# A two-layer decoder on one core: where the first batch's cross attention and feed-forward steps are issued

### What does this kernel compute?

```python
# layer 0: attention, sampled cross attention, mixture of 8 experts (top 2)
x = x + L0_ffn(layernorm(x))
# layer 1
x = x + L1_attn(layernorm(x))          # linear attention, silu(q), silu(k), rotated
x = x + L1_xattn(layernorm(x), ctx)    # softmax(q k / sqrt(8), causal mask) v, 16 heads
x = x + L1_ffn(layernorm(x))

def fp4_quant_dequant(x):              # blocks of 16
    scale = max(max(abs(x_block)) / 6, 1e-12)
    return GRID[searchsorted(MID, abs(x / scale))] * sign(x) * scale

def L1_ffn(x):
    gate = fp4_linear(x, w_gate); y = fp4_linear(x, w_up)   # 128 -> 352
    return fp4_linear(silu(gate) * y, w_down)               # 352 -> 128
```

### What does the change do?

The first batch's steps get explicit places. Its steps 0 to 42 (the linear attention and the cross attention up to the 13th group's scores) are issued in slots 10 to 56 of the second batch's experts. Steps 43 to 52 come together ahead of the second batch's step 2, steps 53 to 58 ahead of steps 3 to 8, and the feed-forward from step 59, one step each, ahead of steps 9 to 51. The feed-forward is cut into single steps: one quantising operation per step and array, five steps from one hidden tile to the next, so the tail has 102 steps and not 77. The second batch's cross attention uses banks 0 to 3 (two for scores, one for transposed probabilities, one for results, where it had three, two and two). The operations computed are the same.

```diff
--- before.py
+++ after.py
@@ -292,8 +292,9 @@
 
 
 
-        PREPARE, SETTLE, READY, TAIL = 10, 29, 18, 77
-        EARLY, LATE = 30, 29
+        PREPARE, SETTLE, READY = 10, 29, 18
+        QUANT, HIDDEN = 59, 71
+        TAIL = QUANT + 43
         OUT_SLOT = 2 * FC
         TILE_SLOT = OUT_SLOT + NT
         SLOTS_MOE = TILE_SLOT + 3 * TILES
@@ -306,9 +307,9 @@
             return (4 * b + 3, 3, 3, tail_banks(b)[3], tail_banks(b)[3])[layer]
 
 
-        S_BANKS = ((4, 5), (0, 1, 2))
-        PT_BANKS = ((6,), (3, 4))
-        Y_BANKS = ((7,), (5, 6))
+        S_BANKS = ((4, 5), (0, 1))
+        PT_BANKS = ((6,), (2,))
+        Y_BANKS = ((7,), (3,))
         GU_BANKS = (((4, 5),), ((0, 1), (2, 3)))
         HT_BANKS = ((6,), (4, 5))
         DOWN_BANKS = ((7,), (6, 7))
@@ -318,14 +319,16 @@
         U_BANKS = ((4, 5), (2,))
         XG_BANK = (6, 3)
 
+        EARLY_AT = [10, 10, 18] + [18 + (k - 2) * 25 // 27 for k in range(3, 30)] + [k + 14 for k in range(30, 43)]
+        LATE_AT = [2] * 10 + [3, 4, 5, 6, 7, 8] + [k - 50 for k in range(QUANT, TAIL)]
+
         def early_steps(s):
 
-            w, span = max(0, s - TILE_SLOT + 2), SLOTS_MOE - TILE_SLOT + 2
-            return range(w * EARLY // span, (max(0, s - TILE_SLOT + 3)) * EARLY // span)
+            return [k for k in range(len(EARLY_AT)) if EARLY_AT[k] == s]
 
         def late_steps(k):
 
-            return range(*(min(TAIL, EARLY + j * (TAIL - EARLY) // LATE) for j in (k, k + 1)))
+            return [len(EARLY_AT) + i for i in range(len(LATE_AT)) if LATE_AT[i] == k]
 
         def by_tanh(b, i):
 
@@ -598,7 +601,7 @@
                 beside_samples(n, prepare, settle)
             for k in range(len(SETTLE_HALF), SETTLE):
                 settle(1, k)
-            for k in range(EARLY):
+            for k in range(len(EARLY_AT)):
                 tail(0, k)
             for k in range(TAIL):
                 for j in late_steps(k):
@@ -777,8 +780,8 @@
                 elif k == 54:
                     act.wait_ge(e_yturn, b + 1)
                     evacuate(yT[:, b, :], bank[S_BANKS[b][0]]).then_inc(e_yT, 1)
-                elif k in (62, 65):
-                    h = (62, 65).index(k)
+                elif k in (QUANT + 11, QUANT + 16):
+                    h = (QUANT + 11, QUANT + 16).index(k)
                     half = slice(2 * P * h, 2 * P * h + 2 * P)
                     act.wait_ge(f_xturn, 2 * b + h + 1)
                     evacuate(xT[:, b, half], bank[XT_BANK[b]][:, half]).then_inc(f_xT, 1)
@@ -795,18 +798,15 @@
                         if n >= 2:
                             act.wait_ge(e_yh, n - 1)
                         evacuate(probT[:, n % 2, :], bank[PT_BANKS[b][j % len(PT_BANKS[b])]][0:C, :]).then_inc(e_pts, 1)
-                if k >= 63:
-                    c = k - 63
-                    if c % 2 == 1 and c // 2 < NT:
-                        u = b * NT + c // 2
+                for t in range(NT):
+                    u = b * NT + t
+                    if k == HIDDEN + 5 * t + 1:
                         act.wait_ge(f_gu, u + 1)
                         if u >= 2:
                             act.wait_ge(f_h, u - 1)
-                        gb = GU_BANKS[b][(c // 2) % len(GU_BANKS[b])][0]
+                        gb = GU_BANKS[b][t % len(GU_BANKS[b])][0]
                         act.activation(sg[:, u % 2, :], bank[gb][:, 0:FI], ACT.Silu).then_inc(f_silu, 1)
-                    if c % 2 == 1 and 0 <= (c - 5) // 2 < NT:
-                        t = (c - 5) // 2
-                        u = b * NT + t
+                    if k == HIDDEN + 5 * t + 13:
                         act.wait_ge(f_hturn, u + 1)
                         if u >= 2:
                             act.wait_ge(f_y, u - 1)
@@ -1266,36 +1266,22 @@
                     dve.wait_ge(e_y, b + 1)
                     residual(b, bank[S_BANKS[b][1]])
                     norm_stats(b)
-                elif k == 59:
-
-                    for o in range(5):
-                        quantise_x(b, 0, o)
-                    for o in range(5):
-                        quantise_x(b, 0, 5 + o)
-                        quantise_x(b, 1, o)
-                elif k == 60:
-                    for o in range(5, 10):
-                        quantise_x(b, 1, o)
-                if k >= 63:
-                    c = k - 63
-                    if c % 2 == 1 and c // 2 < NT:
-                        t = c // 2
-                        u = b * NT + t
+                if 0 <= k - QUANT < 10:
+                    quantise_x(b, 0, k - QUANT)
+                if 5 <= k - QUANT < 15:
+                    quantise_x(b, 1, k - QUANT - 5)
+                for t in range(NT):
+                    u, o = b * NT + t, k - HIDDEN - 5 * t - 2
+                    if o == 0:
                         dve.wait_ge(f_silu, u + 1)
                         ub = GU_BANKS[b][t % len(GU_BANKS[b])][1]
                         dve.tensor_tensor(hf[:, u % 2, :], sg[:, u % 2, :], bank[ub][:, 0:FI],
                                           ALU.mult).then_inc(f_h, 1)
                         dve.wait_ge(f_h, u + 1)
-                    if c % 2 == 1 and c // 2 <= NT:
-
-                        t = c // 2
-                        for o in range(5):
-                            if t >= 1:
-                                quantise_hidden(b, t - 1, 5 + o)
-                            if t < NT:
-                                quantise_hidden(b, t, o)
-                    if c % 2 == 1 and 0 <= (c - 7) // 2 < NT:
-                        finish(b, (c - 7) // 2)
+                    if 0 <= o < 10:
+                        quantise_hidden(b, t, o)
+                    elif o == 13:
+                        finish(b, t)
 
             def soften(b, j):
 
@@ -1741,20 +1727,19 @@
                 elif k == 55:
                     pe.wait_ge(e_yT, b + 1)
                     out_proj(bank[S_BANKS[b][1]], b, ew[:, 3 * D:4 * D], row("ep", D), e_y)
-                elif k in (61, 64):
-                    h = (61, 64).index(k)
+                elif k in (QUANT + 10, QUANT + 15):
+                    h = (QUANT + 10, QUANT + 15).index(k)
                     pe.wait_ge(f_xq, 2 * b + h + 1)
                     for t in (2 * h, 2 * h + 1):
                         ins = pe.transpose(bank[XT_BANK[b]][:, t * P:t * P + P], xq[:, t, :], ident[:])
                     ins.then_inc(f_xturn, 1)
-                if k >= 63:
-                    c = k - 63
-                    if c % 2 == 0 and c // 2 < NT:
-                        gate_up(b, c // 2)
-                    if c % 2 == 0 and 0 <= (c - 4) // 2 < NT:
-                        turn_hidden(b, (c - 4) // 2)
-                    if c % 2 == 0 and 0 <= (c - 6) // 2 < NT:
-                        down(b, (c - 6) // 2)
+                for t in range(NT):
+                    if k == HIDDEN + 5 * t:
+                        gate_up(b, t)
+                    elif k == HIDDEN + 5 * t + 12:
+                        turn_hidden(b, t)
+                    elif k == HIDDEN + 5 * t + 14:
+                        down(b, t)
 
             def kvu(b, t):
                 with_bias(bank[tail_banks(b)[(1 + t) % 4]][:, 0:3 * D], xT[:, b, t * P:t * P + P],
```

### What does the profiler show before the change?

The page is one execution under the profiler, slowest core; times in us unless marked ns, Lnnn a source line. Parts: engine busy times, 40 slices in busy tenths (PEclk is TensorE's granted clock), DMA queues, the critical chain, the costliest instruction groups (busy, mean ns, idle before and its releaser), DMA issues.

```text
span 522.6 us, 9528 instructions
## 1 busy us (share of the span) xinstructions
PE 399.3 (76%) x3795; PEld 327.1 (63%) x3795; DVE 301.8 (58%) x731; ACT 143.0 (27%) x287; POOL 95.0 (18%) x95
## 2 busy tenths in 40 slices
PE   6987966586566887895799993699786377998265
PEld 3656866576525787873779882586585245697135
DVE  6478899979873479512423442632213986552685
ACT  1221232232131242330233231222830112353031
POOL 5141022406073024005001205000001100000000
PEclk8887555555569889899799998556657575898575
DMA  8708354432065169419146701000000000000000
GB/s 248 225 8 220 121 175 149 146 122 97 3 230 180 66 227 305 138 50 348 61 161 223 251 26 41 0 1 0 0 2 0 1 0 17 5 1 1 1 0 20
DMA packets 25911, 50.56 MB, mean 97 GB/s; under 512 B 3226, under 2 KB 17786, under 8 KB 25868
## 3 DMA queue, kind: packets, MB, share of 16 engines
q1 hardware_dynamic: 24844, 47.87, 28.7%
q0 software_dynamic: 1024, 2.10, 1.2%
HBM read 44.29 MB, written 5.67 MB: 96 GB/s over the span
## 4 chain that ended last, share of the span: by engine, by line
PE 47%; DVE 28%; issue 12%; POOL 6%; DMA 3%; ACT 3%; SPq 1%; POOLq 0%; DVEq 0%; ACTq 0%
PE psum L1379 40%; PE psum L1787 4%; DMA xSlot<-xD 2%; DVE shared L1023 2%; DVE scratch L1034 2%; DVE stats L859 2%; DVE scratch L1032 1%; POOL xD L566 1%; DVE xn L871 1%; POOL rstd L504 1%; POOL yGot L578 1%; POOL shared L557 1%; DVE qamax L904 1%; DVE hidden L1178 1%; DVE scratch L919 1%
## 5 line engine op out<-in xcount | busy, mean ns | idle before, releaser
L1379 PE MATMUL psum<-shared 78*128 78x32 bf16 (+2 forms) x2142 | 113.6, 209 | 44.3 <-DVE shared L1023 29.1
L1379 PEld LDWEIGHTS psum<-shared 78*128 78x128 bf16 (+1 forms) x2142 | 92.4, 118 | 51.4 <-issue 32.9
L1379 PE MATMUL psum<-xgT,wR 128*128 128x128 f32 x480 | 65.7, 294 | 2.2 <-ACT xgT L611 1.6
L1379 PEld LDWEIGHTS psum<-xgT,wR 128*128 128x128 f32 x480 | 62.6, 210 | 3.1 <-issue 2.1
L1178 DVE TENSOR_TENSOR hidden<-gSilu,psum 128x512 f32<-128x512 f32 x37 | 25.4, 686 | 66.3 <-PE psum L1379 64.7
L611 ACT ACTIVATE shared<-psum 77x512 f32<-77x512 f32 (+3 forms) x68 | 28.5, 448 | 64.5 <-PE psum L1379 43.5
L1379 PEld LDWEIGHTS psum<-ve,shared 77*128 77x128 f32 x256 | 41.9, 249 | 0.0
L1379 PE MATMUL psum<-ve,shared 77*128 77x9 f32 x256 | 40.4, 288 | 0.0
L503 POOL TENSOR_SCALAR varEps<-moments 128x4 f32<-128x4 f32 x14 | 3.8, 271 | 198.6 <-DVE moments L862 198.6
L659 ACT COPY shared<-psum 128x320 f32<-128x320 f32 x32 | 23.1, 724 | 54.2 <-DVE scratch L1032 54.2
L1379 PE MATMUL psum<-wR,hidden 128*128 128x128 f32 x240 | 32.6, 279 | 3.6 <-DVE hidden L1178 2.6
(11 more groups left out here) (235 smaller groups left out, 589.5 us busy)
## 6 DMA issues: line engine op xcount, KB each, us to landing
wR<-in_wE SPq DMA_DIRECT2D x30, 768.0 KB, 4.4
shared<-placesD SPq DMA_DIRECT2D x32, 400.0 KB, 3.7
xD<-ySlot SPq DMA_DIRECT2D x2, 960.0 KB, 9.2
yD<-ySlot SPq DMA_DIRECT2D x30, 64.0 KB, 4.0
xSlot<-xD SPq DMA_DIRECT2D x6, 256.0 KB, 4.2
wS<-in_wS SPq DMA_DIRECT2D x1, 768.0 KB
x<-in_x SPq DMA_DIRECT2D x2, 256.0 KB, 3.1
out<-x SPq DMA_DIRECT2D x8, 64.0 KB, 1.6
```

Of the source, the lines that this page charges most:

```text
L1379: return pe.matmul(o, lhsT, rhs, start=start, stop=stop)
```

### How long did it take before?

| what | value |
|---|---|
| median of 3 runs | 529.43 us (526.63 to 530.47) |
| profiled execution: own time, span | 524.44 us, 522.6 us |
| TensorE (PE) busy | 399.3 us (76%) |
| VectorE (DVE) busy | 301.8 us (58%) |
| ScalarE (ACT) busy | 143.0 us (27%) |
| GpSimd (POOL) busy | 95.0 us (18%) |
| mean granted TensorE clock | 0.741 |

### What did the forecast say?

Successive bounds were TensorE in the second batch's experts, the wait for gathered rows, TensorE at half clock, then VectorE; 347 + 55 + 50 + 42.6 = 495 us of span, some 7 us more timed: 502 us, range 486 to 520.

### What happened to the run time?

Slower: a run takes 4.3% more time than it did.

The changed kernel takes 547.12 us (median of 4 runs, 541.21 to 548.17), the kernel before 528.87 us in the runs beside it: ratio 1.0433, 95% interval 1.0362 to 1.0505, slower. The profiled execution took 548.17 us with a span of 546.3 us. TensorE's granted clock differs between executions of one kernel, so ratios compare the faster executions of each kernel, and the one slower execution that was profiled (535.35 us, with the cross attention out of the experts' slots) is read for times only where its clock is at 1.00.

A forecast was written before the change was run, and what follows sets the result against it.

The forecast's parts named there:

- The experts' stage grows by 18.5 us: Second batch's experts: about 10 of 16 cross-attention groups move under them, adding 10 x 1.85 = 18.5 us at full clock.
- The other groups fill the wait for the gathered rows: Behind the experts: the other 6 groups, 11 us, fill the wait for gathered rows, which arrive near 345 us.
- The linear attention takes 55 us without a cross attention in its way: Second batch's linear attention, from near 347 us: estimated 55 us with single quantising steps beside it, 118 us before.
- The second batch's cross attention takes 50 us: Second batch's cross attention with the rest of the first batch's feed-forward and fewer PSUM banks: 50 us, 35 us before.
- What follows is unchanged: From behind the second batch's cross attention, 480 us, to the end: 42.6 us, unchanged.
- Timed runs lie some 7 us above the profiled span: Whole kernel: some 7 us added to the 495 us span to give the timed 502 us.
- The strongest way to a slower kernel: Last two shared stages: lock step, program-order waits, TensorE at half clock, 75 us each, about 540 us; slower chance 0.06.

### Why was the prediction wrong?

The prediction was 502 us, faster; measured were 547.12 us against 528.87 us before. The main cause is that TensorE waited for ScalarE in both stages that got new work. The cross attention's transposed probabilities have one PSUM bank, the next transposition waits until ScalarE has copied the last one out, and ScalarE comes to that copy behind Silus and Exps that now alternate and load a table of 1.28 us at each change. The waits cost time themselves (13.3 us between 312 and 383 us) and then TensorE's clock, from 1.00 to 0.50. With a second bank for the first batch alone the kernel took 521.82 us (0.992 of the kernel before in the runs beside it, where the change stands at 1.043), with the one alternating Silu of the feed-forward made from Tanh alone 529.14 us (1.010), and with both 506.22 us (0.966). Both together took 41.7 us off the span, more than the 23.7 us by which the change had lengthened it.

- **"The experts' stage grows by 18.5 us": the term that failed first.** It was priced as TensorE's work at full clock in a stage that TensorE fills. From its first to its last tile the stage grew by 42.1 us, from 54.5 to 96.7 us. With the second bank it took 84.4 us, 12.2 less: that much was waiting and lost clock. Another 11.4 us came from squeezing the linear attention into fewer slots: with no cross attention in the slots the stage took 65.9 us with the squeeze and 54.5 us without it. Each engine works in program order, so a step that needs VectorE's norm right after it was begun left TensorE idle for 2.7 to 3.5 us. What remains of the 42.1 us is 18.5 us, the work as priced; each of these figures is from one execution, and an agreement this close is in part luck. The prediction counted work and no waits.
- **"The other groups fill the wait for the gathered rows": right in kind, too short.** From the last tile to the added rows took 30.6 us and not 17.4 us, with the last groups at half clock and 0.83 us of waiting for ScalarE in three of them. With the second bank it took 20.7 us.
- **"The linear attention takes 55 us without a cross attention in its way": right.** It took 48.1 us, where the stage took 118.4 us before. These 70 us are the gain that the change is worth, and they came, 7 us more than forecast.
- **"The second batch's cross attention takes 50 us": mis-sized.** The prediction set 50 us where the stage without its output projection took 35 us before. With the projection, which took some 6 us before, this is 56 us; it took 75.7 us against 41.5. The prediction had bounded the stage by its time at full and at half clock, 35 and 66 us, and taken the middle. The clock was at full speed from 436 us until a wait of 1.21 us behind the two table loads, and at half speed for the 50 us that followed, with TensorE busy for 47.7 of them. Without these loads the stage took 59.3 us, near what was forecast. In all five traces with the loads the clock fell behind this wait, in both without them it held for some 20 us more; in three of the five it came back before the stage's end, with stages of 69.0 to 71.8 us.
- **"What follows is unchanged": nearly.** From the residual to the end took 39.7 us and not 36.3 us. No run shows why.
- **"Timed runs lie some 7 us above the profiled span": did not hold.** The median of the changed kernel lies 0.8 us above the profiled span. An execution's own time lay 1.8 us above its span before and 1.9 us after; the rest of the 7 us was that the execution profiled before, with 524.44 us, was a quick one. This made the forecast higher and so hid some 5 us of the miss.
- **The strongest way to a slower kernel** was named as engines waiting in program order with TensorE at half clock and two stages of 75 us, at 540 us (a sum to which the 7 us were not added), with a chance of 0.06. That is the kind of thing that happened, and the second batch's cross attention did take 75.7 us; but the linear attention, the other stage named, ran well with 48.1 us, and the experts' stage, where most was lost, was left at its 18.5 us.

With both repairs the kernel came within 5 us of the 502 us. Errors that cancel are a part of that: the rows were added at 360.3 and not 345 us, and the linear attention took 46.5 and not 55 us.

That the early part lost most of the time agrees with a run that leaves the first batch's cross attention out of the experts' slots, issues it in one piece behind them and gives the linear attention its old slots back: 0.984 of the time before (0.971 to 0.997), with the feed-forward in single steps as in the change.

The Trainium skill, "ScalarE: Activation LUTs", section "Table sets: the hidden batching unit", says to group activations by table set rather than by function, and that Exp and Tanh share a set. The trace agrees: no load stands between Tanh and Exp where Tanh made the Silu, and two of 1.28 us stand around each Silu between Exps. The Trainium skill, "TensorE: Matmul & The Clock Gate", section "A second HAM failure mode: psum-queue depth-cycling", tells of short idle gaps from the turn of PSUM banks that make the clock swing. The trace agrees: beside the experts the granted clock was 0.88 from 339 to 352.3 us with one bank and 1.00 there with two.

What stays open: without the table loads the second batch's cross attention still took 59.3 us against 41.5 us before. How much of that is the feed-forward's work, how much the smaller number of banks and how much the clock that falls near its end was not separated, and whether a second bank for its transposed probabilities would hold the clock was not tried.

### What carries over to other kernels?

When work is moved under an engine that is already full, price the waits that it brings, not only its busy time: look for a buffer that is used once per step and whose release stands in another engine's program behind unrelated work. Moving stages beside each other also merges their programs on the small engines; if the two use different table sets on ScalarE, each alternation puts a load in front of whatever stands behind it. And a wait of 1 us on TensorE can cost far more than itself, if the clock falls with it: here one of 1.21 us went with a stage that was 10 to 16 us longer.

### What did the runs show of the hardware?

- TensorE stayed at half clock while the records show it busy without a gap: 28.00 of 28.00 us from 452 to 480 us at 0.50. In the kernel before, the same kind of work ran from 452 to 480 us with 27.26 us busy at 1.00. In the kernel before the clock had risen during a row of score matmuls without other work between them, in the changed kernel it fell behind a wait of 1.21 us. With the second bank it fell behind the same wait and rose again in the same kind of work, at 449 us; why there and not in the changed kernel stays open.
- The length of a wait does not decide alone. Beside the experts TensorE waited 2.51 us three times: behind the wait that ended at 324.84 us the next matmuls ran at full speed, behind those at 335.85 and 349.40 us the clock fell and was back at 1.00 by 342 and 355 us. Behind the 1.21 us in the second batch's cross attention it was at 0.50 from 450 to 500 us.
- Two table loads per expert tile cost TensorE next to nothing once the bank was doubled: they were in ScalarE's timeline as before, and its transpositions waited 0.7 us in all for ScalarE's copies from 312 to 360 us. Here a load cost what stood behind it.
- The switch of the table showed as 1.28 us and nothing more: the Exp behind the load at 347.02 us began at 348.32 us, 0.02 us after the load's end.
